# A graph network kernel: edge passes reordered in pairs of layers, and fewer columns looked up by TensorE

## The edit

The constant `KPE` becomes 2, 2, 2 and 3, and holds in all five layers; the columns that TensorE no longer looks up are gathered by POOL. In the second pass the first products of the edges are made, and waited for, in pairs of layers (0 and 1, then 2 and 3) in place of all four at once, with the PSUM banks given out to match; ScalarE does the four `leaked` steps of a chunk between the three columns that it weighs for the same chunk, and keeps the finished edge products of the chunk before among them; VectorE's `leaky_edges` and `weigh` are spread otherwise over the eight columns. The work of the second pass is the same in kind and amount.

```diff
@@ -38,7 +38,7 @@
...
 ON_ACT = 3
-KPE = (2, 3, 3, 3)
+KPE = (2, 2, 2, 3)
 KMAX = max(KPE)
...
@@ -374,7 +374,7 @@
...
-            return KPE[n % 4] if n < CH else KMAX
+            return KPE[n % 4]
...
@@ -424,7 +424,7 @@
...
             i = (n - CH * LH) % (L - LH)
-            return psum[:, i % 2 * 2:i % 2 * 2 + 2, i // 2 * 2 * P:(i // 2 + 1) * 2 * P]
+            return psum[:, i // 2 * 2:i // 2 * 2 + 2, i % 2 * 2 * P:(i % 2 + 1) * 2 * P]
...
@@ -866,18 +866,20 @@
...
-            def leaked(g):
+            def leaked(g, i):
                 a, c, _, _, ring, _, l0, layers = pass_of(g)
-                for i in range(layers):
-                    act.wait_ge(ya_ps, nth(g, i) + 1 if a == 0 else nth(g, 0) + 2 * (i % 2 + 1))
-                    if i >= 2:
-                        act.wait_ge(ya_sb, nth(g, i) - 1)
-                    if a == 0 and c >= 2:
-                        act.wait_ge(act_out[a][c % 2], 16 * layers * (c // 2))
+                if a == 0:
+                    act.wait_ge(ya_ps, nth(g, i) + 1)
+                    if c >= 2:
+                        act.wait_ge(act_out[0][c % 2], 16 * layers * (c // 2))
                         settle()
-                    nc.scalar.activation(in_halves(ring[:, i, :]), ya(nth(g, i)), ACT.Identity,
-                                         bias=be_leak[:, l0 + i:l0 + i + 1], scale=LEAK).then_inc(ya_z, 1)
+                else:
+                    act.wait_ge(ya_ps, nth(g, i // 2 * 2) + 2)
+                    if i % 2:
+                        act.wait_ge(ya_sb, nth(g, i))
+                nc.scalar.activation(in_halves(ring[:, i, :]), ya(nth(g, i)), ACT.Identity,
+                                     bias=be_leak[:, l0 + i:l0 + i + 1], scale=LEAK).then_inc(ya_z, 1)
...
@@ -912,7 +914,7 @@
...
                     copy_attr(c + 1)
-                leaked(c)
+                leaked(c, 0)
                 one_hot1_act(c)
...
@@ -943,31 +945,38 @@
...
+            def weighed(c, s, k):
+                for h in range(H):
+                    weight = es_w[:, bass.ds(c * K + k, 1), h]
+                    nc.scalar.activation(msg2[:, s % 2, k, F + h * WH:F + (h + 1) * WH], gather2[:, s, k, F:W2R],
+                                         ACT.Copy, scale=weight)
             def messages(c, s, n):
+                leaked(CH + c, 0)
                 act.wait_ge(g2_ready[s], n * (16 * K))
...
                 settle()
-                for k in range(ON_ACT):
-                    for h in range(H):
-                        weight = es_w[:, bass.ds(c * K + k, 1), h]
-                        nc.scalar.activation(msg2[:, s % 2, k, F + h * WH:F + (h + 1) * WH], gather2[:, s, k, F:W2R],
-                                             ACT.Copy, scale=weight)
-                    keep_edges(c, k)
+                weighed(c, s, 0)
+                leaked(CH + c, 1)
+                if c:
+                    keep_edges(c - 1, 2)
+                weighed(c, s, 1)
+                if c:
+                    keep_edges(c - 1, 3)
+                if c + 1 < CH:
+                    copy_attr(CH + c + 1)
+                leaked(CH + c, 2)
+                weighed(c, s, 2)
+                leaked(CH + c, 3)
                 copy(msg2[:, s % 2, :, 0:F], gather2[:, s, :, 0:F]).then_inc(hopcopy, 1)
-                keep_edges(c, ON_ACT)
-                if c + 2 < CH:
-                    copy_attr(CH + c + 2)
-                if c + 1 < CH:
-                    leaked(CH + c + 1)
-            copy_attr(CH + 1)
-            leaked(CH)
+                keep_edges(c, 0)
+                keep_edges(c, 1)
             act.wait_ge(w_ready, 1)
-            for i in range(LOOPS):
-                for s in range(SL):
-                    messages(i * SL + s, s, i + 1)
-            for c in range(FULL, CH):
+            for c in range(CH):
                 messages(c, c % SL, c // SL + 1)
+            keep_edges(CH - 1, 2)
+            keep_edges(CH - 1, 3)
...
@@ -1176,28 +1185,32 @@
...
-                _, _, _, of, _, e1, _, layers = pass_of(g)
+                _, _, _, of, _, e1, _, _ = pass_of(g)
                 pe.wait_ge(at_sb, g + 1)
                 settle()
-                if layers == 1:
-                    n = nth(g, 0)
-                    if n >= 2:
-                        pe.wait_ge(ya_sb, n - 1)
-                        settle()
+                n = nth(g, 0)
+                if n >= 2:
+                    pe.wait_ge(ya_sb, n - 1)
+                    settle()
+                for u in range(2):
+                    ins = mm(ya(n)[:, u, :], e1[:, 0, u * P:(u + 1) * P], of[:, g % 2, :], start=True, stop=True)
+                ins.then_inc(ya_ps, 1)
+            def first_pair(c, i0):
+                g = CH + c
+                _, _, _, of, _, e1, _, _ = pass_of(g)
+                if i0 == 0:
+                    pe.wait_ge(at_sb, g + 1)
+                if c:
+                    pe.wait_ge(ya_sb, nth(g, i0) - 2)
+                settle()
+                for i in (i0, i0 + 1):
                     for u in range(2):
-                        ins = mm(ya(n)[:, u, :], e1[:, 0, u * P:(u + 1) * P], of[:, g % 2, :], start=True, stop=True)
-                    ins.then_inc(ya_ps, 1)
-                    return
-                for i in range(2):
-                    if g > CH:
-                        pe.wait_ge(ya_sb, nth(g, i) - 1)
-                        settle()
-                    for d in (0, 2):
-                        for u in range(2):
-                            half = slice(u * F, (u + 1) * F)
-                            ins = mm(ya(nth(g, i + d))[:, u, :], e1[half, i + d, u * P:(u + 1) * P], of[half, g % 2, :],
-                                     start=True, stop=True)
-                    ins.then_inc(ya_ps, 2)
+                        half = slice(u * F, (u + 1) * F)
+                        ins = mm(ya(nth(g, i))[:, u, :], e1[half, i, u * P:(u + 1) * P], of[half, g % 2, :],
+                                 start=True, stop=True)
+                ins.then_inc(ya_ps, 2)
...
@@ -1273,9 +1286,9 @@
...
-            def second_halves(c):
-                for i in range(L - LH):
+            def second_pair(c, i0):
+                for i in (i0, i0 + 1):
                     m = c * (L - LH) + i
...
@@ -1293,14 +1306,15 @@
...
             pe.wait_ge(fold_sb, 4)
-            first_halves(CH)
-            transpose_attr(CH + 1)
             for c in range(CH):
+                first_pair(c, 0)
                 if c + 1 < CH:
-                    first_halves(CH + c + 1)
-                second_halves(c)
-                if c + 2 < CH:
-                    transpose_attr(CH + c + 2)
+                    transpose_attr(CH + c + 1)
+                if c:
+                    second_pair(c - 1, 2)
+                first_pair(c, 2)
+                second_pair(c, 0)
+            second_pair(CH - 1, 2)
             pe.wait_ge(e_sb, CH * (L - LH))
...
@@ -1757,6 +1771,8 @@
...
             ON_DVE = K - ON_ACT
+            LEAKY_AT, WEIGH_AT = (0, 1, 4, 5), (2, 3, 6, 6, 7)
+            assert len(LEAKY_AT) == L - LH and len(WEIGH_AT) == ON_DVE
...
@@ -1770,17 +1786,19 @@
...
                     prev = run2[:, s % 2, k, :]
-                    if c + 1 < CH and k < L - LH:
-                        leaky_edges(CH + c + 1, k)
-                    if n1 is not None and k >= ON_ACT:
-                        if k == ON_ACT:
+                    if c + 1 < CH and k in LEAKY_AT:
+                        leaky_edges(CH + c + 1, LEAKY_AT.index(k))
+                    if n1 is not None:
+                        if k == min(WEIGH_AT):
                             dve.wait_ge(g2_ready[s1], n1 * (16 * K))
-                        weigh(c + 1, s1, k).then_inc(msg_steps, 1)
+                        for d in range(ON_DVE):
+                            if WEIGH_AT[d] == k:
+                                weigh(c + 1, s1, ON_ACT + d).then_inc(msg_steps, 1)
                     dve.wait_ge(gat_steps, (c + 2) * K + (k + 1))
+            dve.sem_inc(gat_steps, 2 * K)
             for i in range(L - LH):
                 leaky_edges(CH, i)
-            dve.sem_inc(gat_steps, 2 * K)
             dve.wait_ge(g2_ready[0], 16 * K)
...
```

## What the kernel has to compute

```python
h = relu(layernorm(x))
x = x + attention_and_hops(h)            # per edge: sums over dst of h[src], alpha[:, head] * h[src]
h = relu(layernorm(x))
for l in range(5):                        # N = 3125, D = 64, E = 103125
    hn = leaky(h @ W1[l] + b1[l]) @ W2[l] + b2[l]
    e = leaky(edge_attr @ We1[l] + be1[l]) @ We2[l] + be2[l]
    msg = hn[src] * e * dot_scale[l]
    agg = segment_sum(msg, dst)
    out = h + agg * res_w[l]
    h = layernorm(out) * ln_g[l] + ln_b[l]
x = x + h
```

## Where the time went without the edit

| what | before |
|---|---|
| median time | 6050.99 us |
| profiled execution, its own time | 6030.81 us |
| its span | 6029.0 us |
| granted TensorE clock, mean | 0.927 |
| PE busy | 5112.4 us (85%) |
| DVE busy | 5014.3 us (83%) |
| ACT busy | 3985.4 us (66%) |
| POOL busy | 4196.2 us (70%) |

### Its profile

How to read it: one execution, slowest core, us unless ns; L and a number is a source line. 1 busy time by engine, 2 the same in 40 slices (tenths; PEclk the granted TensorE clock), 3 DMA queues, 4 the chain that set the end, 5 groups by cost and what they waited for, 6 DMA issues and landing times.

```text
span 6029.0 us, 136779 instructions
## 1 busy us (share of the span) xinstructions
PE 5112.4 (85%) x51740; PEld 4773.3 (79%) x51741; DVE 5014.3 (83%) x12331; ACT 3985.4 (66%) x6477; POOL 4196.2 (70%) x4150
## 2 busy tenths in 40 slices
PE   7999936766666667999989999799998999889996
PEld 7998925555555556999979999799997999889996
DVE  8998866566666566999979999899998999989997
ACT  5877716566666563777757777477775777667774
POOL 6777776566666653777767777677776777767776
PEclk9999958888888887999979999799997999989998
DMA  4555526666666663444434444344443444334443
GB/s 124 136 136 131 131 63 223 216 220 223 224 225 224 209 215 100 119 119 120 118 81 121 120 119 122 83 121 121 121 120 82 121 121 119 107 97 121 121 121 82
DMA packets 505660, 828.66 MB, mean 137 GB/s; under 512 B 111341, under 2 KB 217846, under 8 KB 491948
## 3 DMA queue, kind: packets, MB, share of 16 engines
q1 hardware_dynamic: 372892, 654.22, 31.9%
q0 software_dynamic: 132112, 165.69, 15.5%
HBM read 385.08 MB, written 434.48 MB: 136 GB/s over the span
## 4 chain that ended last, share of the span: by engine, by line
PE 38%; DVE 28%; POOL 8%; issue 6%; DMA 5%; ACT 2%; SPq 0%; DVEq 0%; POOLq 0%; ACTq 0%
PE psum L1420 21%; DVE arena L1835 8%; PE psum L1289 7%; PE psum L1198 6%; POOL gring L733 5%; DVE by_lane L1903 4%; DVE arena L1554 3%; DVE psum L1886 3%; POOL agg L740 3%; DMA dst_f<-pe_src 2%; PE psum L1285 2%; DVE es_w L1835 2%; DVE xin L1835 2%; DVE arena L1770 2%; DVE gring L1875 1%
## 5 line engine op out<-in xcount | busy, mean ns | idle before, releaser
L733 POOL DMA_INDIRECT gring<-tableh,src_i x2551 | 2563.0, 1005 | 926.2 <-issue 721.7
L1420 PE MATMUL psum<-penalty,arena 125*128 125x192 bf16 x25290 | 2408.7, 247 | 153.0 <-DVE gring L1835 71.2
L1420 PEld LDWEIGHTS psum<-penalty,arena 125*128 125x128 bf16 x25290 | 2115.1, 98 | 197.1 <-issue 188.2
L733 POOL DMA_INDIRECT gring<-table,src_i x1364 | 1410.3, 1034 | 728.2 <-issue 404.4
L1835 DVE TENSOR_SCALAR arena<-dst_f,node_id 125x768 bf16<-125x768 f16 (+1 forms) x4176 | 1573.1, 423 | 21.7 <-DMA dst_f<-pe_src 19.6
L1024 ACT COPY run<-by_lane 128x512 f32<-128x512 f32 x505 | 571.4, 1131 | 663.2 <-DVE by_lane L1903 652.7
L1770 DVE SCALAR_TENSOR_TENSOR arena<-arena,mask 128x324 f32<-128x324 f32 x808 | 442.5, 548 | 462.2 <-ACT arena L956 462.0
L1198 PE MATMUL psum<-by_lane,mask_x 64*128 64x256 f32 x1616 | 347.0, 601 | 501.8 <-DVE arena L1554 443.8
L1198 PEld LDWEIGHTS psum<-by_lane,mask_x 64*128 64x128 f32 x1616 | 271.1, 317 | 556.7 <-issue 523.3
L1903 DVE TENSOR_TENSOR_SCAN by_lane<-mask_x,psum 128x256 f32<-128x256 f32 x1010 | 632.4, 665 | 0.2
L1420 PE MATMUL psum<-penalty,es_w 125*128 125x192 bf16 x3757 | 554.4, 246 | 0.0
(11 more groups left out here) (292 smaller groups left out, 8126.3 us busy)
## 6 DMA issues: line engine op xcount, KB each, us to landing
rows<-arena SPq DMA_DIRECT2D x101, 1296.0 KB, 5.0
acts<-arena SPq DMA_DIRECT2D x505, 256.0 KB, 3.8
arena<-acts SPq DMA_DIRECT2D x505, 256.0 KB
rowsg<-run SPq DMA_DIRECT2D x505, 256.0 KB
dst_f<-pe_src SPq DMA_DIRECT2D x531, 93.8 KB
gring<-tableh,src_i POOLq DMA_INDIRECT x2551
rows<-run SPq DMA_DIRECT2D x101, 256.0 KB
gring<-table,src_i POOLq DMA_INDIRECT x1364
```

The source lines that it names most:

```text
L733: pool.indirect_dma_start(ring[:, s, k, :], None, table, bass.IndirectOffsetOnAxis(ap=src_i[:, c * K + k:c * K + k + 1], axis=0))\
L1420: ins = mm(found(n)[:, m, :], hot_at(n // 2, j)[:, at:at + P], parts[:, j, :, :].rearrange("q a f -> q (a f)"), start=(j == 0), stop=(j == ...
```

## Timing with the edit

The kernel needs nearly the same time, 0.41% more.

The changed kernel takes 6066.43 us (median of 11 timed executions, 6058.07 to 6084.3) against 6043.78 us for the kernel before (median of 11, ten of them 6031.51 to 6053.39 and one of 13647.49), whose runs were repeated beside it. The ratio is 1.0041, with a 95% interval of 1.0029 to 1.0053: slower by 0.4%. The forecast had been 6185 us, in a range of 6085 to 6300 us, slower by over 2%.

A forecast was written before the change was run, and what follows sets the result against it. The prediction took the second pass as bound by a chain of hand-overs and the layers by POOL; 6051 us, less 245 us in the second pass, plus 380 us in the layers, gave 6186 us, forecast as 6185 us, range 6085 to 6300 us.

The forecast's parts named there:

- POOL has no slack in the layers, and TensorE's and VectorE's savings bring nothing there: In the layers: POOL's idle is nearly all issue, so 353 more gathers, 1.28 us each, add about 380 us.
- The second pass gives 245 us: Second pass: most waits for ScalarE's copy go; at 11.2 us a chunk, 2.4 us off 101 chunks, about 245 us gained.
- Spreading the weighings lengthens more gathers: Second pass: VectorE's wider-spread weighing lengthens some more gathers, so 11.2 us a chunk, above POOL's floor of 10.7 us.
- The way to a faster kernel that the forecast named: Narrower one-hots end contention: layers add 260 us, second pass gains 305 us, about 6005 us; faster by over 0.3%: chance 0.08.
- The direction, slower: Whole kernel: slower by over 0.3%, chance 0.88; forecast 6185 us.

## Review

### Why the prediction was wrong on the size

**The main cause of the outcome.** POOL's indirect gathers set the time of both stretches. In the five layers 353 more of them (2,904 in place of 2,551) cost 362 us, which is 62.7 us in layer 0 and 72.0 to 77.2 us in each other layer. In the second pass the new order takes the waits for ScalarE out of POOL's queue and gains 335 us. Which part of the new order does it (the pairs on TensorE, ScalarE's order, VectorE's) was not run apart; only the placing of VectorE's weighings was. Applied alone to the kernel before, the new columns cost 345 us (6387.27 us); the new second pass alone gains 321 us (5720.78 us); their sum, +24 us, is the measured +23 us. With one gather left out of each chunk where TensorE looks up two columns, 379 in all, and nothing else changed, the changed kernel took 5620.05 us in place of 6066.43.

**POOL has no slack in the layers, and TensorE's and VectorE's savings bring nothing there: right.** The forecast added about 380 us and the layers grew by 362. It had taken 1.28 us a gather, and the layers' gathers took 1.27 to 1.28 (742.49 us for 581 of layer 4). In layers 1 to 4 a gather had taken 1.32 us before, so all became cheaper there, and the 353 more cost only 1.03 us each on balance. What made them cheaper was not tested. TensorE lost a quarter of its matmuls and got more idle time and longer matmuls, and the layers became longer.

**The second pass gives 245 us: the step that failed.** The mechanism was right: the waits for ScalarE's copy (3.0 us a chunk) went, and POOL, which now idles almost only on issue, became the floor. The term was mis-sized by 90 us, in three pieces:

- The forecast took 11.2 us a chunk afterwards, above the 10.7 us that POOL's busy and issue time had already given. It measured 1082.6 / 101 = 10.72 us. That is 48 us.
- It took 600 / 44 = 13.64 us a chunk before, from the middle of the pass. The whole pass's gathers took 1389.6 / 101 = 13.76 us. That is 12 us.
- It left out the end of the pass. POOL's first node gather waits for the pass's last stores of rows, 51.5 us before and 23.1 us afterwards. That is 28 us. The shorter wait came back in the two other kernels with this pass and the same weighings (26.9 and 27.3 us). What shortens it was not tested.

**Spreading the weighings lengthens more gathers: right in direction, wrong in its reason, and far too dear.** The forecast held that VectorE's weighings (its products of gathered rows with the heads' weights), spread wider, lengthen more gathers, and put 0.5 us a chunk on it, some 50 us in all. With the weighings moved back close together the pass's gathers got 11 us shorter (1.020 against 1.034 us busy) and the kernel 22 us faster. It is not the number of gathers met: from 1300 to 1600 us, 134 of 228 overlap a weighing when these are close together and 109 of 225 when they are spread. But the gathers of the changed kernel, weighings spread, were shorter than those of the kernel before, 1.034 against 1.067 us. The new order as a whole made gathers cheaper, which the forecast had as dearer. Why is not settled. The traces show what goes with it. From 1300 to 1600 us of the kernel before, 110 gathers of under 1.0 us met 0.01 us of weighing each and 44 of over 1.2 us met 0.65 us; in the changed kernel, the same 300 us hold 149 of the short ones and 19 of the long (22 and 59 lie between). A gather that met a weighing took 1.23 us on average before (66 of 176), 1.11 us in the changed kernel (109 of 225) and 1.03 us with the weighings close together; one that met none took 0.95, 0.95 and 0.98 us. So it is what a meeting costs that fell, not how often gathers and weighings met.

**The range.** It went from 6085 to 6300 us, 100 us down from the forecast of 6185 us. The second pass's error of 90 us and the layers' of 18 us both pointed down and together went past that, and the kernel before measured 7 us less than the 6051 us that the sum starts from. The way to a faster kernel that the forecast named had the pass at 10.6 us a chunk and gathers in the layers at 1.24 us; the first half came about nearly (10.72 us), the second did not (1.27 to 1.28 us). The direction, slower, came out as forecast, but by 23 us where 134 us had been forecast: the net of two terms of 335 and 362 us lost most of its size when one of them was off by a quarter, and a little more would have turned its sign.

### What to carry to other kernels

If an engine's gaps in a stretch are nearly all issue time, and it hardly waits for a neighbour, suspect that it sets that stretch, even where others show 95% busy, and move no work onto it before a run with some of its work left out has said otherwise. When its waits in a stretch are removed, take its busy plus issue time in that stretch as the new floor, count the end of the stretch (here 28 us of waiting for stores) as well, and put a surcharge on it only with a row that shows one. Where a change trades one large term for another, predict the parts one by one: here the kernel with the new second pass and without the new columns was 5% faster (5720.78 us).

### What the runs showed of the hardware that was not expected

**A gather that meets a weighing takes longer.** The timeline of the changed kernel in the second pass, rows of POOL and VectorE:

```profile
1501.82 0.94 POOL L733 DMA_INDIRECT gring<-table,src_i  x1 [0.30 <-issue]
1501.88 0.75 DVE L1568 SCALAR_TENSOR_TENSOR arena<-psum,be_c,arena 128x512 f32<-128x512 f32 x1 [1.86 <-ACT arena L881]
...
1502.54 0.55 DVE L1786 SCALAR_TENSOR_TENSOR arena<-arena,mask 128x324 f32<-128x324 f32 x1
...
1503.01 0.42 DVE L1768 TENSOR_TENSOR arena<-gring,es_w 128x260 f32<-128x260 f32 x1
1503.07 1.18 POOL L733 DMA_INDIRECT gring<-table,src_i  x1 [0.30 <-issue]
...
1503.35 0.55 DVE L1786 SCALAR_TENSOR_TENSOR arena<-arena,mask 128x324 f32<-128x324 f32 x1
...
1503.81 0.42 DVE L1768 TENSOR_TENSOR arena<-gring,es_w 128x260 f32<-128x260 f32 x1
```

And of the kernel before, where the weighing is L1754:

```profile
1310.13 1.31 POOL L733 DMA_INDIRECT gring<-table,src_i  x1 [0.30 <-issue]
1310.20 0.42 DVE L1754 TENSOR_TENSOR arena<-gring,es_w 128x260 f32<-128x260 f32 x1
```

A gather beside two fused multiply-adds (L1568 and the start of an L1786) takes 0.94 us; one that meets two weighings (L1768, a product of two SBUF operands) and the L1786 between them takes 1.18 us. Between 1300 and 1600 us one takes 1.63 us. The multiply-add of the running sums (L1786, L1770 before) does not lengthen a gather by itself: from 1300 to 1600 us of the kernel before, 62 gathers overlapped it for over 0.5 us and met no weighing, and took 0.95 us on average. In the changed kernel the reading is less clean: 37 of the 109 gathers that met a weighing stayed under 1.0 us, and the 19 of over 1.2 us met 0.30 us of weighing and 0.79 us of L1786 each.

The Trainium skill, in "SBUF — State Buffer", section "Who interferes with whom", says that a VectorE instruction with two SBUF inputs contends with a GpSimd instruction that reads SBUF, and infers that `tensor_tensor` leaves descriptor generation alone. As far as the overlap of times shows it, this case goes with the first for the weighings (1.23 us against 0.95 us before) and not for L1770, both of whose tensors the kernel has in SBUF too (0.95 us); and it goes against the second, since the gathers that the weighings lengthen are DMAs that POOL issues. No run changed the weighings' operands to test it.

**TensorE with less to do was granted less clock.** Windows of 4700 to 5100 us, in the layers; the columns are the window, its length, busy time and number of instructions of PE, PEld, DVE, ACT and POOL, the granted clock, DMA share and GB/s. First the kernel before:

```profile
4700.00:5100.00 400.00, 379.81 (x4548) 373.85 (x4547) 386.22 (x941) 299.36 (x363) 307.65 (x304) 1.00 0.45 121
```

Then the changed kernel:

```profile
4700.00:5100.00 400.00, 289.68 (x3034) 279.19 (x3033) 316.79 (x843) 232.92 (x326) 304.87 (x313) 0.88 0.40 108
```

With 4,548 matmuls in 400 us the clock stood at 1.00, all of the stretch at the upper level of 2.4 GHz; with 3,034 it was 0.88 on the mean, part of it at the lower one of 1.2 GHz. The mean of a lookup's matmul went from 247 to 268 ns (3300 to 3900 us). In these windows TensorE has 33% fewer matmuls and only 24% less busy time, 95 ns of it for a matmul in place of 84. It did not set the time here: with 379 gathers left out and TensorE's work the same, the kernel got 446 us faster, at a granted clock of 0.87 in 3300 to 3900 us.
